# Six gate products as one-pass products of split operands, and a rearranged end of the hyperbolic layer

**Trace summary.** How to read it: one execution, slowest core, us unless ns; L and a number is a source line. 1 busy time by engine, 2 the same in 40 slices (tenths; PEclk the granted TensorE clock), 3 DMA queues, 4 the chain that set the end, 5 groups by cost and what they waited for, 6 DMA issues and landing times.

```text
span 1855.7 us, 28479 instructions
## 1 busy us (share of the span) xinstructions
PE 1802.7 (97%) x9192; PEld 1457.5 (79%) x9192; DVE 1671.9 (90%) x2691; ACT 1380.0 (74%) x1716; POOL 0.8 (0%) x7
## 2 busy tenths in 40 slices
PE   8999999999689999999999999999999999999997
PEld 3666655667489999998888888888888888888775
DVE  2788868888899999995999999999999999999997
ACT  2767657777689999997777777777777777777674
POOL 0000000000000000000000000000000000000000
PEclk9999999999889999999999999999999999999998
DMA  9976767788635566565999999999999999999992
GB/s 385 371 274 253 278 239 275 269 323 312 222 113 189 198 201 202 184 201 207 342 352 346 347 348 348 346 354 347 347 350 350 347 346 353 346 349 346 349 352 94
DMA packets 76959, 545.49 MB, mean 294 GB/s; under 512 B 8673, under 2 KB 8673, under 8 KB 11233
## 3 DMA queue, kind: packets, MB, share of 16 engines
q1 hardware_dynamic: 76896, 544.64, 79.9%
HBM read 542.51 MB, written 2.10 MB: 293 GB/s over the span
## 4 chain that ended last, share of the span: by engine, by line
PE 79%; DVE 8%; issue 5%; ACT 4%; DMA 3%; SPq 0%; DVEq 0%; ACTq 0%
PE acc L437 66%; PE epi L437 9%; PE epi L667 4%; DVE adj_lo L1106 3%; DMA ring<-in_adj 2%; DMA ring<-in_adj_rows 1%; DVE t L1112 1%; ACT adj_hi L1003 1%; ACT ring L912 1%; DVE t L1106 1%; ACT pair L958 0%; ACT lifted L939 0%; DVE stats L1126 0%; ACT work L958 0%; DVE ring L1106 0%
## 5 line engine op out<-in xcount | busy, mean ns | idle before, releaser
L1106 DVE TENSOR_TENSOR adj_lo<-ring,adj_hi 128x1024 fp32r<-128x1024 f32 x794 | 922.1, 1221 | 69.8 <-ACT adj_hi L1003 65.2
L1003 ACT ACTIVATE adj_hi<-ring 128x1024 fp32r<-128x1024 f32 x794 | 779.2, 1048 | 69.5 <-PE acc L437 38.9
L437 PE MATMUL acc<-adj_hi,value_hi 128*128 128x512 f32 x1280 | 508.6, 397 | 5.2 <-DVE adj_lo L1106 4.9
L437 PE MATMUL acc<-adj_hi,value_lo 128*128 128x512 f32 x1280 | 499.7, 390 | 0.0
L437 PE MATMUL acc<-adj_lo,value_hi 128*128 128x512 f32 x1280 | 499.2, 390 | 0.0
L437 PEld LDWEIGHTS acc<-adj_hi,value_hi 128*128 128x128 f32 x1280 | 241.0, 188 | 60.1 <-issue 7.3
L437 PEld LDWEIGHTS acc<-adj_lo,value_hi 128*128 128x128 f32 x1280 | 240.8, 188 | 52.5 <-issue 3.4
L437 PEld LDWEIGHTS acc<-adj_hi,value_lo 128*128 128x128 f32 x1280 | 240.6, 188 | 50.9
L1106 DVE TENSOR_TENSOR ring<-ring,xT 128x1536 f32<-128x1536 f32 (+2 forms) x65 | 146.4, 2253 | 5.3 <-ACT work L922 5.2
L667 PE MATMUL epi<-ident,ring 128*128 128x128 f32 x1024 | 133.6, 277 | 4.9 <-ACT ring L912 4.9
L1486 DVE CUSTOM_DVE_ANT_0 ring<-ring,work 128x4096 f32<-128x4096 f32 x31 | 137.2, 4425 | 1.1
(11 more groups left out here) (216 smaller groups left out, 2053.0 us busy)
## 6 DMA issues: line engine op xcount, KB each, us to landing
ring<-in_adj SPq DMA_DIRECT2D x448, 1024.0 KB, 4.8
ring<-in_adj_rows SPq DMA_DIRECT2D x64, 1024.0 KB, 5.2
x_in<-in_x_nodes SPq DMA_DIRECT2D x8, 256.0 KB, 14.0
out<-x_gru SPq DMA_DIRECT2D x8, 256.0 KB, 5.3
xT<-in_x_feats SPq DMA_DIRECT2D x1, 1792.0 KB, 23.4
w<-in_weights SPq DMA_DIRECT2D x1, 704.0 KB, 10.7
w<-in_weights SPq DMA_DIRECT2D x1, 384.0 KB, 23.8
brow<-in_rows SPq DMA_DIRECT2D x1, 320.0 KB, 12.6
```

The source lines that it names most:

```text
L437: return nc.tensor.matmul(o, lhsT, rhs, start=start, stop=stop)
L1003: nc.scalar.activation(adj_hi[hi_buffer(p, c, h)][:, :, :], ring[:, c, part, :], ACT.Copy).then_inc(hi_ready, 1)
L1106: return v.tensor_tensor(o, a, b, op)
```

**Starting point.**

- time, median of 3 runs: 1858.9 us (1857.73 to 1859.17)
- the profiled execution: time, span: 1857.45 us, 1855.7 us
- TensorE, matmuls (PE): 1802.7 us busy, 97% of the span
- VectorE (DVE): 1671.9 us busy, 90%
- ScalarE (ACT): 1380.0 us busy, 74%
- gated layer's blocks, 105 to 229 us: busy in each 31 us: PE 31.0, DVE 26.7 to 27.0, ACT 21.5 to 22.1

**Reference program.**

```python
def _L0_gnn_ref(states, adj, W_msg, b_msg, W_ih, W_hh, b_ih, b_hh):
    agg = adj @ states
    msg = relu(agg @ W_msg.T + b_msg)
    gi = msg @ W_ih.T + b_ih              # six products of 128 x 128 with the block's nodes
    gh = states @ W_hh.T + b_hh
    i_r, i_z, i_n = jnp.split(gi, 3, axis=-1)
    h_r, h_z, h_n = jnp.split(gh, 3, axis=-1)
    r, z = sigmoid(i_r + h_r), sigmoid(i_z + h_z)
    n = jnp.tanh(i_n + r * h_n)
    return (1.0 - z) * n + z * states
...
x = _layernorm(x + _L0_gnn_ref(x, adj, ...))
x = _layernorm(x + _L1_gnn_ref(x, adj, ...))   # hyperbolic layer
x = _layernorm(x + _L2_gnn_ref(x, adj, H_v))   # s = x @ H_v; softmax over adj * s; alpha @ x
x = _layernorm(x + _L3_gnn_ref(x, v, adj, adj, ...))
```

**Patch.** The six gate products are each replaced by three one-pass products (weights, messages and features in a high and a low part). ScalarE makes the high parts of the weights once, of the features and the messages in each block (a second relu pass writes the rounded message); VectorE makes the low parts by subtraction, in place for the messages and weights. The score's spreading uses transposes. At the end of the hyperbolic layer the minimum of the first attention row is taken over other pieces: over the first 3072 columns earlier, the next 512 and the last 512 later, where it was 1536, 2048 and 512; and a table load of ScalarE stands ahead of the last score row instead of behind it.

```diff
-MIN_BEGUN = 3 * BW
+MIN_KNOWN, MIN_NEXT = (BLOCKS - 2) * BW, (BLOCKS - 1) * BW
...
             def gru_gates(b):
-                pe.wait_ge(act_part, b + 1)
                 if isinstance(b, int) and b == 0:
-                    pe.wait_ge(first_feats_loaded, 16)
-                feats = xT[:, bass.ds(b * BW, BW)]
+                    pe.wait_ge(gates_split, 2)
+                pe.wait_ge(msg_split, b + 1)
+                def three(o, side, g, start, stop):
+                    hi, lo = ((msg_hi, msg_lo), (feats_hi, feats_lo))[side]
+                    mm(o, gate_hi[side][:, g, :], hi[:, :], start=start, stop=False)
+                    mm(o, gate_hi[side][:, g, :], lo[:, :], start=False, stop=False)
+                    return mm(o, gate_lo[side][:, g, :], hi[:, :], start=False, stop=stop)
                 for g in range(2):
-                    mm(e[1 + g][:, :], weight(W_IH + g), t[0][:, :], stop=False)
-                    mm(e[1 + g][:, :], weight(W_HH + g), feats, start=False)
-                mm(e[3][:, :], weight(W_IH + 2), t[0][:, :])
-                mm(e[4][:, :], weight(W_HH + 2), feats).then_inc(mm_done, 1)
+                    three(e[1 + g][:, :], 1, g, True, False)
+                    three(e[1 + g][:, :], 0, g, False, True)
+                three(e[4][:, :], 1, 2, True, True)
+                three(e[3][:, :], 0, 2, True, True).then_inc(mm_done, 1)
...
             def hyper_score(b):
                 for q in range(QT):
-                    last = mm(SCORE_BANK[:, q * P:(q + 1) * P],
-                              score[:, q:q + 1].to_broadcast([P, P]),
-                              ident[:, :])
+                    last = nc.tensor.transpose(SCORE_BANK[:, q * P:(q + 1) * P],
+                                               score[:, q:q + 1].to_broadcast([P, P]), ident[:, :])
...
# ScalarE, gru(b)
+                nc.scalar.activation(feats_hi[:, :], xT[:, bass.ds(b * BW, BW)],
+                                     ACT.Copy).then_inc(feats_rounded, 1)
                 aggregated(GRU, b)
                 nc.scalar.activation(aggT[:, :], acc[:, b % 2, :], ACT.Copy).then_inc(agg_copied, 1)
                 act.wait_ge(mm_done, mm_before(GRU, b) + 1)
-                nc.scalar.activation(t[0][:, :], e[0][:, :], ACT.Relu,
-                                     bias=cols[:, C_MSG:C_MSG + 1]).then_inc(act_part, 1)
+                for part in (t[0], msg_hi):
+                    last = nc.scalar.activation(part[:, :], e[0][:, :], ACT.Relu,
+                                                bias=cols[:, C_MSG:C_MSG + 1])
+                last.then_inc(act_part, 1)
                 round_at(2)
...
# ScalarE, hyper_end()
                 hyper_var(BLOCKS - 1)
+                act.preload_act_table_set(LOG_EXP_SET)
                 hyper_row(BLOCKS - 1)
...
             hyper_end()
-            act.preload_act_table_set(LOG_EXP_SET)
...
# ScalarE, before the first block
+            for i, k in enumerate((W_IH, W_HH)):
+                nc.scalar.activation(gate_hi[i][:, :, :], w[:, k:k + 3, :],
+                                     ACT.Copy).then_inc(gates_rounded, 1)
...
# VectorE, gru(b)
+                dve.wait_ge(feats_rounded, b + 1)
+                tt(feats_lo[:, :], feats, feats_hi[:, :].bitcast(FP32), ALU.subtract)
+                dve.wait_ge(act_part, b + 1)
+                tt(msg_lo[:, :], t[0][:, :], msg_hi[:, :].bitcast(FP32),
+                   ALU.subtract).then_inc(msg_split, 1)
                 subtract_at(b, 2, splitting)
...
             def first_row_known():
                 dve.wait_ge(first_logits, 1)
                 dve.wait_ge(score_ready, BLOCKS - 2)
-                first_row(slice(0, (BLOCKS - 2) * BW))
+                first_row(slice(0, MIN_KNOWN))
+                return counted(first_minimum(0, slice(0, MIN_KNOWN), 2))

             def first_row_next():
                 dve.wait_ge(score_ready, BLOCKS - 1)
-                first_row(slice((BLOCKS - 2) * BW, (BLOCKS - 1) * BW))
-                then(first_minimum(0, slice(0, MIN_BEGUN), 2))
+                first_row(slice(MIN_KNOWN, MIN_NEXT))

             def first_row_end():
-                then(first_minimum(1, slice(MIN_BEGUN, (BLOCKS - 1) * BW), 3))
+                counted(first_minimum(1, slice(MIN_KNOWN, MIN_NEXT), 3))
                 dve.wait_ge(score_ready, BLOCKS)
-                first_row(slice((BLOCKS - 1) * BW, N))
-                then(first_minimum(2, slice((BLOCKS - 1) * BW, N), 4))
+                first_row(slice(MIN_NEXT, N))
+                then(first_minimum(2, slice(MIN_NEXT, N), 4))
...
# VectorE, before the first block
+            for i, k in enumerate((W_IH, W_HH)):
+                dve.wait_ge(gates_rounded, i + 1)
+                tt(gate_lo[i][:, :, :], w[:, k:k + 3, :], gate_hi[i][:, :, :].bitcast(FP32),
+                   ALU.subtract).then_inc(gates_split, 1)
```

More of the change, by code:

```diff
@@ L240, in build @@
         t = [pair[:, i, :] for pair in (t01, t23, t45) for i in range(2)]
+        msg_lo, msg_hi = over("msg_lo", t01_at, BW), over("msg_hi", t01_at + 4 * BW, BW)
+        feats_hi, feats_lo = over("feats_hi", t23_at + 4 * BW, BW), over("feats_lo", t45_at, BW)
+        gate_at = (CHUNKS - 1) * 4 * BW
+        gate_hi = [over("gate_hi_ih", lifted_at + gate_at, 3, P),
+                   over("gate_hi_hh", top_part_at + gate_at, 3, P)]
+        gate_lo = [over("gate_lo_ih", w_at + W_IH * 4 * P, 3, P),
+                   over("gate_lo_hh", w_at + W_HH * 4 * P, 3, P)]
         agg_hi, agg_lo = over("agg_hi", agg_at, BW), over("agg_lo", agg_at + 4 * BW, BW)
@@ L304, in build @@
         gate_lin = sem("gate_lin")
+        gates_rounded, gates_split = sem("gates_rounded"), sem("gates_split")
+        feats_rounded, msg_split = sem("feats_rounded"), sem("msg_split")
         y_squared, y_root_ready = sem("y_squared"), sem("y_root_ready")
@@ L1031, in _ @@
             act.wait_ge(bias_ready, 1)
+            for i, k in enumerate((W_IH, W_HH)):
+                nc.scalar.activation(gate_hi[i][:, :, :], w[:, k:k + 3, :],
+                                     ACT.Copy).then_inc(gates_rounded, 1)
             round_chunk(GRU, 1, 1)
+            act.wait_ge(first_feats_loaded, 16)
             gru(0)
+            act.wait_ge(feats_loaded, 16)
             with act.Fori(1, BLOCKS - 2) as b:
```

**Estimate beforehand.** TensorE was taken to bound the gated stage. Savings of 3.3 us (gates), 2.7 us (score) and 1.5 us (end), about 7 us in sum, gave 1852.0 us, range 1846.5 to 1857.0 us.

**Outcome.** The edit hardly moved the run time (+0.35%).

| | before | after |
|---|---|---|
| time, median of 14 runs | 1857.01 us (1854.19 to 1859.17) | 1863.86 us (1860.49 to 1865.94) |
| profiled execution: time, span | 1857.45, 1855.7 us | 1860.74, 1859.0 us |
| ratio | | 1.0035, interval 1.0027 to 1.0042 |

A forecast was written before the change was run, and what follows sets the result against it.

The forecast's parts named there:

- TensorE bounds the gated layer and eighteen one-pass products take 1.05 us less than the six in float32: Gated layer, each block: TensorE has almost no idle time; gate products fall from 5.15 to 4.1 us.
- In the middle six blocks VectorE takes most of it back; 0.2 us each remain: Gated layer, middle blocks: second relu delays ScalarE's chain about 0.6 us, beyond VectorE's 0.54 us slack; 0.2 us saved each.
- The first and the last block keep 1.05 us each: Gated layer, first and last block: they lack the message chain through ScalarE and VectorE, so each saves the full 1.05 us.
- the 3.3 us forecast for the gates: Gated layer, all eight blocks: 0.2 us in each middle block and 1.05 us in first and last, about 3.3 us saved.
- The score's transposes save 0.45 us a block, 2.7 us in six: Score products: four single-pass transposes replace eight records of 0.89 us; 2.7 us saved, some perhaps eaten by transfers.
- The end of the hyperbolic layer saves 1.5 us: End of hyperbolic layer: the 2.29 us minimum shrinks to a quarter of its columns, counted as 1.5 us saved.
- Transposes and end together: Score products and end of the hyperbolic layer: savings of 2.7 us and 1.5 us.
- the way to the slower side: Six blocks: ScalarE and VectorE chain 1 us longer beyond TensorE's saving, transfers absorb score's part; about 1863 us; slower: chance 0.05.

**Why the prediction was wrong.**

The step that failed is one that the sum left out: that a longer program moves a later loop, and that this has a price. The time rose by 0.35%, 6.9 us, and the main cause is outside the gated layer: the change moved the attention's loop in TensorE's program by 22 instructions, and since then its instructions are fetched anew in each of the later rounds. 59 packets of instructions come instead of 41, TensorE waits 3.6 us at the head of both later rounds, and the attention loses 9.3 us in the profiled execution. With the loop moved on by 80 more instructions and the whole change kept, the kernel took 1855.0 us, with 41 packets, about 9 us less; with the loop moved by 48 instructions and nothing of the change, the kernel before went from 1856.2 to 1873.0 us, with 59 packets. With the whole change and the loop moved by only 32 more, it stayed at 59 packets and took 1870.4 us, so the added waits are no help by themselves.

The Trainium skill, page "Runtime: NRT & Kernel Launch", section "Instruction fetch mechanics", says that instructions come in 16 KiB blocks of 256 and that TensorE's instruction memory has room for 2048 of them, which makes eight blocks. The packets agree (0.67 MB in 41 is 16.3 KB each). By that figure eight blocks would just fit; here the runs with 40 or 41 packets fit a loop over seven blocks and those with 59 a loop over eight. The same section says that a taken branch "whose target isn't in the current 2-page window" stalls for a fetch. The trace of the kernel before differs: its loop of 1604 instructions, 6.3 blocks, goes back to its start twice with 41 packets in all and no such wait, so here more than two blocks were held. The count of seven and eight is a fit and not a reading: it rests on one unknown, how many instructions stand ahead of the program, and every run fits a number between 40 and 61.

The forecast was that the kernel becomes about 7 us faster. Its steps:

- *TensorE bounds the gated layer and eighteen one-pass products take 1.05 us less than the six in float32.* Nearly right in price: 4.20 us after, 5.15 us before, 0.95 us less.
- *In the middle six blocks VectorE takes most of it back; 0.2 us each remain.* The mechanism was right: the second relu lengthens ScalarE's chain, VectorE's slack of 0.54 us is used up, and TensorE waits 0.66 and 0.39 us for the subtractions. Hardly anything remains, though: 31.59 us from message to message before, 31.56 us after. With the message's low part left out, a pass of ScalarE and a subtraction of VectorE together, the distance fell to 30.97 us. So the chain over these two engines paces the block; which of the two passes would be enough to lengthen it was not tested, as both engines are ready within 0.1 us of each other.
- *The first and the last block keep 1.05 us each.* This failed too. The first block took 31.76 us (42.88 to 74.64 us) against 31.58 us; the chain of waits leads there through an adjacency transfer that lands at 64.88 us, so it is the transfers that seem to end it, which no run tested. The last block's gates stand between the last message and the next layer's first products: 45.20 us before (263.59 to 308.79 us), 44.62 us after (263.90 to 308.52 us), but 45.91 us with the whole change and the loop moved on, so no sure gain is there either. With the gates alone and the loop in place the kernel took 1858.7 us beside 1856.8 us, a ratio of 1.0006 (0.9997 to 1.0015): the 3.3 us forecast for the gates are not there.
- *The score's transposes save 0.45 us a block, 2.7 us in six.* About right in a block: between the products of the hyperbolic layer's later blocks (361.74 to 469.41 us before, 359.67 to 465.85 us after) the mean distance of four fell from 26.92 to 26.55 us. The whole stretch from the layer's first block products to its last (308.79 to 494.14 us before, 308.52 to 490.12 us after) became 3.75 us shorter, of which 1.32 us lie in the one block ahead of these four, where a transfer of 4.89 us stood on the chain of waits before; that part was not forecast.
- *The end of the hyperbolic layer saves 1.5 us.* Behind the last score it does: from the score's products to the second row's minimum it was 10.29 us before and 8.84 us after. But the minimum over 3072 columns, 3.36 us, now stands ahead of the last block's vector work, which begins 3.98 us after the block's products start instead of 2.51 us. Before, and behind it after:

```profile
494.14 1.14 PE L437 MATMUL epi<-w,agg_pair 128*128 128x130 f32 x8
...
496.65 1.13 DVE L1112 SCALAR_TENSOR_TENSOR t<-epi,sc,top_part 128x128 f32<-128x128 f32 x4
```

```profile
490.12 1.14 PE L447 MATMUL epi<-w,agg_pair 128*128 128x130 f32 x8
490.21 3.36 DVE L1452 CUSTOM_DVE_ANT_0 ring<-ring,work 128x3072 f32<-128x3072 f32 x1
...
494.10 1.13 DVE L1137 SCALAR_TENSOR_TENSOR t<-epi,sc,top_part 128x128 f32<-128x128 f32 x4
```

From these block products to the second row's minimum it was 25.72 us before and is 25.36 us after. So 0.4 us are left of the 1.5 us. Transposes and end together were forecast at 4.2 us, and alone they gave 1851.9 us beside 1856.2 us, a ratio of 0.9972, 5.2 us: near in sum, but by luck, as the end brought less and the score's stretch more than was counted.

- *The step that was missing.* The sum held only what instructions take and wait for; that a longer program moves a later loop against the blocks in which it is fetched was in no term. It cost about 9 us (1863.9 us, and 1855.0 us with the loop moved on). Named as the way to the slower side, at about 1863 us, were the longer chain of ScalarE and VectorE and the transfers; that the time came out near it was chance.

Why a new fetch costs 9 us in one place and 15 to 17 us in others shows in the traces. In the changed kernel the two waits, with the short one behind the first, are 8.3 us, and TensorE's granted clock falls to 0.50 (1.2 GHz) behind one of them. In the kernel before with its loop moved they are 10.3 us, and in the changed kernel with its loop moved too little 11.8 us; in both the clock falls to 0.50 at either round's head, and its mean over the 20 us from the wait's start is 0.83. Why the waits differ in length was not looked into.

Left open: the whole change with its loop moved on stood at 1855.0 us, and the kernel before with the transposes and the rearranged end alone at 1851.9 us. The difference goes with TensorE's granted clock: seven of the ten executions of the first had a mean of 0.985 or 0.986 and took 1854.3 us or more, while the other three (0.988 and 0.989) took 1850.5 to 1853.4 us; the second had 0.987 to 0.989 in all seven. Where the clock fell in the slower executions is not known, as the one traced execution of each kernel is among those at 0.988.

**What to carry to other kernels.**

Before a gain on the engine that bounds a stage is summed up, follow the engines that feed it through the same block: here the added passes on ScalarE and VectorE, 0.59 us on their chain, took back the 0.95 us that TensorE's products had become shorter. Compare the packets of the instruction queue before and after any change that lengthens an engine's program, and if they rise, look for waits on "issue" at the head of a large loop far from the change. A loop that nearly fills what an engine holds should be made shorter, or placed on purpose: here a loop of 6.3 blocks ran on one fetch or not, by where it began.

**What the runs showed of the hardware that was not expected.**

A loop of 1604 instructions on TensorE ran three rounds on one fetch (41 packets in all) or was fetched in each (59 packets), by a shift of 22 instructions of its start. A new fetch showed as waits of 3.5 to 3.8 us at the loop's head, mostly followed by a second one of 1.0 to 2.3 us some transposes later, and the two later rounds cost about 9 us in one kernel and 15 to 17 us in two others, of 1857 us. TensorE's granted clock, 1.00 (2.4 GHz) ahead of them, fell to 0.50 (1.2 GHz) close to the end of five of the six long waits and stayed at 1.00 behind the sixth; at 0.50 TensorE did about 6 products a us there, where it does 10 or 11 at 1.00.
